# Two heads on separate 64-row halves of TensorE in both score passes of an attention kernel, with three PSUM bank pairs filled in turn

**Trace summary.** How to read it: one execution, slowest core, us unless ns; L and a number is a source line. 1 busy time by engine, 2 the same in 40 slices (tenths; PEclk the granted TensorE clock), 3 DMA queues, 4 the chain that set the end, 5 groups by cost and what they waited for, 6 DMA issues and landing times. The chain is left out here.

```text
span 1731.9 us, 36415 instructions
## 1 busy us (share of the span) xinstructions
PE 1637.7 (95%) x11990; PEld 1022.1 (59%) x11990; DVE 1154.7 (67%) x1676; ACT 1110.6 (64%) x2280; POOL 174.2 (10%) x326
## 2 busy tenths in 40 slices
PE   6799799999999997899999999999999999999995
PEld 4455333333333334377777777777777777777774
DVE  4988877777777743766666666666666666666634
ACT  2455377777777761576676676666666766667662
POOL 4533300000000002000000000000000000000000
PEclk9999799999999997699999999999999999999997
DMA  4278811111111102110001001000110001001000
GB/s 136 103 191 198 204 53 45 44 44 44 44 44 44 44 9 72 46 26 22 18 26 26 21 18 26 26 20 20 26 26 22 18 26 27 21 18 30 5 2 16
DMA packets 73450, 80.11 MB, mean 46 GB/s; under 512 B 22468, under 2 KB 60664, under 8 KB 73336
## 3 DMA queue, kind: packets, MB, share of 16 engines
q1 hardware_dynamic: 73336, 78.39, 17.3%
HBM read 49.76 MB, written 28.59 MB: 45 GB/s over the span
## 5 line engine op out<-in xcount | busy, mean ns | idle before, releaser
L1027 ACT ACTIVATE pe<-ps_t 128x512 f32<-128x512 f32 x1040 | 607.7, 600 | 343.3 <-PE ps_t L926 340.2
L1080 DVE TENSOR_REDUCE mx<-ps_x 128x1 f32<-128x797 f32 (+1 forms) x320 | 316.4, 989 | 276.4 <-PE ps_x L882 274.7
L926 PE MATMUL ps_t<-qb,kb 98*128 98x512 bf16 x1040 | 402.2, 388 | 18.4 <-issue 15.6
L1080 DVE TENSOR_REDUCE mx<-ps_y 128x1 f32<-128x796 f32 (+1 forms) x320 | 315.0, 984 | 101.8 <-PE ps_y L882 101.6
L1094 DVE TENSOR_TENSOR pl<-pe,ph 128x1024 f16<-128x1024 f32 (+1 forms) x280 | 320.9, 1146 | 70.0 <-ACT ph L1031 66.5
L961 PE MATMUL ps_v<-eh,ph 128*128 128x269 f16 x1040 | 292.6, 281 | 0.0
L962 PE MATMUL ps_v<-el,ph 128*128 128x269 f16 x1040 | 292.5, 281 | 0.0
L963 PE MATMUL ps_v<-eh,pl 128*128 128x269 f16 x1040 | 291.9, 281 | 0.0
L961 PE MATMUL ps_n<-eh,ph 128*128 128x269 f16 x1040 | 289.8, 279 | 0.0
L962 PE MATMUL ps_n<-el,ph 128*128 128x269 f16 x1040 | 289.8, 279 | 0.0
L963 PE MATMUL ps_n<-eh,pl 128*128 128x269 f16 x1040 | 289.2, 278 | 0.0
(11 more groups left out here) (298 smaller groups left out, 1459.3 us busy)
## 6 DMA issues: line engine op xcount, KB each, us to landing
v_cols<-vcut SPq DMA_DIRECT2D x4, 1690.0 KB, 15.2
vb<-v_cols SPq DMA_DIRECT2D x40, 169.0 KB, 2.3
e<-in_ctx SPq DMA_DIRECT2D x4, 1536.0 KB
kb<-k_parts SPq DMA_DIRECT2D x80, 74.9 KB
kb<-k_parts SPq DMA_DIRECT2D x80, 74.7 KB
k_parts<-kp SPq DMA_DIRECT2D x12, 400.0 KB
vb<-v_cols SPq DMA_DIRECT2D x40, 117.0 KB, 2.0
kb<-k_parts SPq DMA_DIRECT2D x80, 49.9 KB
```

The lines of the kernel that those rows point to most:

```text
L926: pe.matmul(tile_bank(o, t), kb[0:KROWS + 2, n, t * P:(t + 1) * P], qb[0:KROWS + 2, n, :], start=True, stop=True).then_inc(st_made, 1)
L1027: nc.scalar.activation(pe32[:, 0 if layer else o % 2, t, :], tile_bank(o, t), ACT.Exp, scale=SCALE).then_inc(exp_done, 1)
L1080: nc.vector.tensor_reduce(mx[:, (o + d) % 2, c:c + 1], src, AX.X, ALU.max).then_inc(chunk_max, 1)
```

**Starting point.**

| what | us |
|---|---|
| median of three runs | 1736.09 (1730.18 to 1741.64) |
| the profiled execution: its span | 1731.9 |
| TensorE busy | 1637.7 (95%) |
| weight loads busy | 1022.1 (59%) |
| VectorE busy | 1154.7 (67%) |
| ScalarE busy | 1110.6 (64%) |
| GpSimd busy | 174.2 (10%) |

**Reference program.**

```python
def layer0(hidden, ctx, bbox):               # 1593 text keys + 8 image tokens
    q, k, v = heads(hidden @ w_q), heads(text @ w_k), heads(text @ w_v)
    out_text = softmax(q @ k.T / sqrt(8)) @ v
    out_ip = softmax(q @ k_ip.T / sqrt(8) + mask_ip(bbox)) @ v_ip
    return (out_text + out_ip) @ w_out + b_out + hidden

def layer1(hidden, ctx, spatial):            # 1597 text keys + 4 image tokens
    probs = softmax(q @ k.T / sqrt(8))
    text_out = probs @ v
    sem = l2norm(probs @ ctx_text) @ l2norm(ctx_ip).T       # 256 wide
    ip_out = (softmax(q @ k_ip.T / sqrt(8) + 0.5 * sem) * spatial) @ v_ip
    return (text_out + ip_out) @ W_out + b_out + hidden

out = layer1(layer0(x, ctx, bbox), ctx, spatial)
```

**Patch.** The rows of the second head move from row 48 to row 64 of the query and key tiles, and each head has its own two rows for the maxima ahead of its 48 rows, so both passes contract 50 rows; the query tile is no longer block-diagonal and half as wide. In the first pass over a pair, the two maxima rows are zero. Each matmul of a score pass becomes one per head, on the rows of its half, into its own bank of a two-bank tile. The maxima of a chunk now cover 400 keys of both heads, and an exponential covers two key tiles of both heads (one tile in the seventh). The tiles ps_x, ps_y and ps_t are filled in turn, 15 fills a step, exponents and maxima alternating; the units of layer 1 stand in five blocks between the fills.

```diff
-KROWS = 96
+HALF = 64
+MROWS = 2
 K_RUNS = ((0, 3), (3, 2), (5, 1))
...
-            qb=sbuf("qb", [P, RING, 2 * S], BF16),
-CHUNK_AT = ({0: (1, 3), 2: (1, 4), 3: (1, 5), 5: (1, 6), 7: (1, 7), 8: (2, 0), 10: (2, 1), 11: (2, 2)},
-            {0: (1, 1), 2: (1, 2), 3: (1, 3), 5: (1, 4), 6: (1, 5), 8: (1, 6), 9: (1, 7), 11: (2, 0)})
-PRODUCTS_AT = {1: (0, 1), 2: (2, 3), 4: (4, 5), 7: (6, 7), 9: (8, 9), 10: (10, 11), 12: (12,)}
+FILLS = 15
+EXP_AT = {0: 0, 2: 1, 4: 2, 6: 3, 8: 4, 10: 5, 12: 6}
+MAX_AT = {1: 0, 3: 1, 5: 2, 7: 3, 9: 4, 11: 5, 13: 6, 14: 7}
+GROUPS = ((0, 1), (2, 3), (4, 5), (6, 7), (8, 9), (12,), (10, 11))
+GROUP_OF = {t: k for k, tiles in enumerate(GROUPS) for t in tiles}
+TURN_AT = 5
+AHEAD = 3
+QUARTER = 400
+PRODUCTS_AFTER = {2: (0, 1), 4: (2, 3), 6: (4, 5), 8: (6, 7), 10: (8, 9), 12: (10, 11), 13: (12,)}
+UNITS_AFTER = {2: (0, 10), 5: (10, 21), 8: (21, 31), 11: (31, 42), 14: (42, 52)}
+UNIT_OUT_AFTER = {2: 0, 4: 1, 5: 2}
+def max_chunk(j):
+    return (1, 8 - AHEAD + j) if j < AHEAD else (2, j - AHEAD)
...
+            r0 = HALF * i + MROWS + DH * j
             sp.dma_start(K["kb"][r0:r0 + DH * parts, n, 0:TXT[layer]], src).then_inc(loaded, 16)
     if first:
-        sp.wait_ge(L["sent"][0], 16 * 6)
     for i in range(2):
-        src = QS[bass.ds(2 * (k + o // B) + i, 1), :, :, o % B, :].rearrange("h j d q -> (h j d) q")
+        sp.dma_start(K["qb"][HALF * i:HALF * i + KROWS, n, :], src).then_inc(loaded, 16)
...
+        def scores_bank(p):
+            return (ps_x, ps_y, ps_t)[p % 3]
+        def maxima_bank(i):
+            return scores_bank(10)[HALF * i:HALF * i + MROWS, 0, S:2 * S]
...
+                def freed_by_exp(k, o, p):
+                    s = 4 * k + o + (p - 3) // FILLS
+                    at_least(pe, exp_done, NE * s + EXP_AT[(p - 3) % FILLS] + 1)
+                def freed_by_max(k, o, p):
+                    s = 4 * k + o + (p - 3) // FILLS
+                    made = 8 * (s + 2) - AHEAD + MAX_AT[(p - 3) % FILLS] + 1
+                    at_least(pe, chunk_max, min(made, 8 * G) if isinstance(s, int) else made)
+                def scores(k, o, p):
+                    d, c = max_chunk(MAX_AT[p])
+                    if not has(k, o, d):
                         return
-                    s, n = 4 * k + o + 1, (o + 1) % RING
-                    hh, e = c // 2, c % 2
+                    s, n = 4 * k + o + d, (o + d) % RING
+                    h, e = c // 4, c % 4
                     if c == 0:
-                        pe.wait_ge(kq_loaded[n], 128 * uses(k, o + 1, RING))
-                    at_least(pe, chunk_max, 8 * s + c - 1)
-                    ps = (ps_x, ps_y)[c % 2]
-                    k0, k1 = (0, CUT[0]) if e == 0 else (CUT[0], NV)
-                    for a in range(k0, k1, 512):
-                        z = min(a + 512, k1)
-                        last = pe.matmul(ps[:, (a - k0) // 512, 0:z - a], qb[0:KROWS, n, hh * P:(hh + 1) * P],
-                                         kb[0:KROWS, n, a:z], start=True, stop=True)
+                        pe.wait_ge(kq_loaded[n], 128 * uses(k, o + d, RING))
+                    if (p - 3) % FILLS in MAX_AT:
+                        freed_by_max(k, o, p)
+                    else:
+                        freed_by_exp(k, o, p)
+                    if not has(k, o, 0):
+                        at_least(pe, chunk_max, 8 * s + c - 1)
+                    if p == 13 and has(k, o, 1):
+                        pe.wait_ge(m_rows, 4 * k + o + 2)
+                    a, z = e * QUARTER, min((e + 1) * QUARTER, NV)
+                    for i in range(2):
+                        rows = slice(HALF * i, HALF * i + KROWS)
+                        last = pe.matmul(scores_bank(p)[:, i, 0:z - a], qb[rows, n, h * P:(h + 1) * P], kb[rows, n, a:z], start=True, stop=True)
                     last.then_inc(chunk_made, 1)
...
                     for hh in range(4):
-                        last = pe.matmul(maxima_bank(o)[:, hh * P:(hh + 1) * P], mp[:, (o + 1) % 2, hh, :], K["identb"][:],
+                        i, h = hh // NH, hh % NH
+                        last = pe.matmul(maxima_bank(i)[:, h * P:(h + 1) * P], mp[:, (o + 1) % 2, hh, :], K["identb"][:],
...
+                    for a, t in enumerate(GROUPS[EXP_AT[p]]):
+                        for i in range(2):
+                            rows = slice(HALF * i, HALF * i + KROWS)
+                            last = pe.matmul(scores_bank(p)[:, i, a * S:(a + 1) * S], kb[rows, n, t * P:(t + 1) * P], qb[rows, n, :],
+                                             start=True, stop=True)
+                    last.then_inc(st_made, 1)
...
                 def step(k, o):
-                    for t in range(NT):
-                        if t == MAX_AT:
+                    for p in range(FILLS):
+                        if p == 9:
                             turn_max(k, o)
-                        exponents(k, o, t)
-                        if t in CHUNK_AT[layer]:
-                            d, c = CHUNK_AT[layer][t]
-                            scores(k, o + d - 1, c)
-                        if t == 6:
+                        if p in EXP_AT:
+                            exponents(k, o, p)
+                        else:
+                            scores(k, o, p)
+                        if p == 6:
                             turn_result(k, o)
-                        if t in PRODUCTS_AT:
-                            products(k, o, PRODUCTS_AT[t])
-                        if layer and has(k, o, -1):
-                            for q in range(4 * t, 4 * t + 4):
+                        if p in PRODUCTS_AFTER:
+                            products(k, o, PRODUCTS_AFTER[p])
+                        if layer and p in UNITS_AFTER and has(k, o, -1):
+                            for q in range(*UNITS_AFTER[p]):
                                 unit(k, o, q)
...
+                    for p, e in EXP_AT.items():
+                        if e == TURN_AT and has(k, o, 1):
                             act.wait_ge(m_turned, s + 2)
-                            nc.scalar.copy(qb[KROWS:KROWS + 2, (o + 1) % RING, :], maxima_bank(o)).then_inc(m_rows, 1)
+                            if has(k, o, 0):
+                                act.wait_ge(st_made, NE * s + e + 1)
+                            for i in range(2):
+                                last = nc.scalar.copy(qb[HALF * i:HALF * i + MROWS, (o + 1) % RING, :], maxima_bank(i))
+                            last.then_inc(m_rows, 1)
...
+                            act.wait_ge(st_made, NE * s + e + 1)
+                            if layer and (not isinstance(s, int) or s >= 1):
+                                act.wait_ge(low_done, NE * (s - 1) + e + 1)
+                            t0, w = GROUPS[e][0], len(GROUPS[e])
+                            dst = pe32[:, 0 if layer else o % 2, t0:t0 + w, :].rearrange("p t (i q) -> p t i q", i=2)
+                            src = scores_bank(p)[:, :, 0:w * S].rearrange("p i (t q) -> p t i q", t=w)
+                            nc.scalar.activation(dst, src, ACT.Exp, scale=SCALE).then_inc(exp_done, 1)
+                            if layer:
+                                act.wait_ge(exp_done, NE * s + e + 1)
+                                nc.scalar.copy(ph[:, o % 2, t0:t0 + w, :], pe32[:, 0, t0:t0 + w, :]).then_inc(half_done, 1)
+                        if e in UNIT_OUT_AFTER:
+                            unit_out(-1, UNIT_OUT_AFTER[e])
...
+                        w = min(QUARTER, NV - QUARTER * (c % 4))
+                        nc.vector.tensor_reduce(mx[:, (o + d) % 2, c, :], scores_bank(p)[:, :, 0:w], AX.X, ALU.max).then_inc(chunk_max, 1)
...
+                        if p in MAX_AT:
+                            chunk(p)
+                        elif p:
+                            low(EXP_AT[p] - 1)
+                    low(NE - 1)
...
```

More of the change, by code:

```diff
@@ L48 @@
 RING = 4
-KROWS = 96
+HALF = 64
+MROWS = 2
+KROWS = MROWS + 48
 Q_PART = (0, 0, 0, 1, 1, 2)
@@ L69, in build @@
         KS = [nc.dram_tensor(f"k_parts_{l}", [H, B, 3, DH, NK], BF16).ap() for l in range(2)]
-        QS = [nc.dram_tensor(f"q_parts_{l}", [H, 6, DH, B, S], BF16).ap() for l in range(2)]
+        QS = [nc.dram_tensor(f"q_parts_{l}", [H, KROWS, B, S], BF16).ap() for l in range(2)]
         VS = [nc.dram_tensor("v_cols_0", [PAIRS, B, P, NT, 2 * VW[0]], F32).ap(),
@@ L90, in build @@
             kb=sbuf("kb", [P, RING, NPAD], BF16),
-            qb=sbuf("qb", [P, RING, 2 * S], BF16),
+            qb=sbuf("qb", [P, RING, S], BF16), no_max=sbuf("no_max", [MROWS * H, U * P], BF16),
         )
@@ L151, in load_pair @@
             src = KS[bass.ds(2 * (k + o // B) + i, 1), o % B, 0:parts, :, 0:TXT[layer]].rearrange("h j d k -> (h j d) k")
-            r0 = 48 * i + DH * j
+            r0 = HALF * i + MROWS + DH * j
             sp.dma_start(K["kb"][r0:r0 + DH * parts, n, 0:TXT[layer]], src).then_inc(loaded, 16)
     if first:
-        sp.wait_ge(L["sent"][0], 16 * 6)
```

(103 more changed lines are left out.)

**Outcome.** The kernel now needs 5.5% less time.

The kernel takes 1640.05 us (median of four runs, 1637.5 to 1642.34) against 1733.34 us before (median of four runs; the 1736.09 us ahead is that of the first three): a ratio of 0.945 with a 95% interval of 0.942 to 0.948, 93 us less. The forecast was 1608 us in a range of 1560 to 1685.

The account below looks back on a forecast made before the run. The prediction took TensorE to bound both attention stages. From 1736 us it took 88 us for layer 1 (40 pairs at 2.2 us) and 40 us for layer 0, giving 1608 us, range 1560 to 1685.

Parts of the forecast that it names:

- Half of 13,044 score columns goes, 2.9 us a pair of layer 1: Layer 1 scores: two heads side by side on row halves stream 6,522 fewer columns, 0.447 ns each, worth 2.9 us a pair.
- 0.7 us a pair are given back to weight loads and waits for ScalarE: Layer 1: twice as many score weight loads, and waits for ScalarE's exponentials and cast between product bursts, cost 0.7 us a pair.
- Layer 0 falls by 1.0 us a pair, 40 us in all: Layer 0 attention: TensorE falls well below its readers, and a pair goes from 10.7 to 9.7 us, saving 40 us.
- estimate of 1.04 us for the wider exponential: Layer 0, ScalarE: an exponential of 1024 elements takes 1.04 us, so seven take 6.8 us where thirteen took 7.8.
- three banks in strict turn would not keep both readers full: Layer 0: three banks refilled in strict turn leave VectorE and ScalarE partly idle, so a pair takes 9.7 us.
- Nothing outside the attention changes: Stretches outside both attentions: no term in the prediction, whose sum took off only 88 us and 40 us.
- The way to slower: the halves run one after the other, 1790 us: Both layers: no column saved; twice the loads and the strict turn add 1.3 us a pair, 1790 us; chance of slower 0.08.

**Why the prediction was right, and where its sizes were off.**

The main cause of the 93 us is that the matmuls of the two heads, on separate 64-row halves, stream through TensorE side by side, so a pair of heads needs half the score columns: two matmuls of 400 columns take 0.17 us, where they take 0.34 one after the other. Two runs show what that is worth. With the same schedule, but both heads' matmuls on the same half, a pair of layer 1 took 24.81 us at full clock in place of 22.06. With the same schedule and every score matmul over the rows of both halves, so that none can run beside another, a pair took 23.89 us in layer 1 and 11.38 in layer 0 (9.99 with the pairing), and the kernel 1750.12 us, 1.1% more than the kernel before. The other parts of the change, three bank pairs in turn and wider exponentials, therefore gave next to nothing by themselves: 0.15 us a pair in layer 1 (23.89 against 24.04), and in layer 0 a loss of 0.67 (11.38 against 10.71). Whether the pairing would have gained as much in the old schedule was not tried.

Step by step:

- *Half of 13,044 score columns goes, 2.9 us a pair of layer 1.* Right in mechanism, a little too large. With both heads on one half the pair took 2.75 us more, which is 6,522 columns at 2.4 GHz (2.72 us). The forecast gave every column 0.447 ns, the mean 24.6 us divided by all columns. That mean takes in time that has nothing to do with score columns, such as a gap of 2 to 4 us once in four pairs (inside the loop the period is 24.04 us); the columns that went cost 0.42 ns each.
- *0.7 us a pair are given back to weight loads and waits for ScalarE.* The term was near in size by luck, and wrong in cause. Weight loads cost nothing that the timeline shows (four matmuls, each with its own weights, in 0.23 us), and no fill of a score bank in layer 1 waited for a reader. What was given back is the change between half-array scores and the products of layer 1, which use the whole array: the scores stand in five blocks between the products, and each block costs about 0.19 us beyond its columns, 0.95 us a pair. With fifteen blocks in place of five a pair took 2.13 us more, 0.21 a block; with scores over the rows of both halves the gaps at the ends of a block were gone. The Trainium skill, "TensorEngine Tiling (Array Packing)", section "Key Properties", says that "Changing tiling mode (not just tile) drains the TensorE"; the trace agrees, with 0.09 to 0.1 us at each change. The net was 1.98 us a pair, where 2.2 were forecast: 2.75 less 0.95, and some 0.15 that the new schedule gave. Over the layer it was 73.3 us, where 88 were forecast; 40 times 1.98 are 79, and the rest lies in the gap once in four pairs (eight of them took 25.2 us in place of 21.9) and at the ends of the layer.
- *Layer 0 falls by 1.0 us a pair, 40 us in all.* It fell by 0.72 us a pair, 27.7 us in all. The estimate of 1.04 us for the wider exponential was good (1.024). That three banks in strict turn would not keep both readers full was right too, but the sum missed that groups of layer 0's products, 0.55 us each, stand in TensorE's list between two fills and hold the later one. With one of seven groups moved to a place where TensorE idled anyway, a pair took 9.63 us and the kernel 1621.65 us, 18 us less. How much the other six groups hold back was not tried.
- *Nothing outside the attention changes.* The forecast had no term for it. The stretch between the layers took 6.6 us more, with the granted clock falling from 1.00 to 0.50 at 6 us into the close in place of 17; and the end 3.1 us more. Why the clock fell sooner stays open, and part of it may differ from one execution to the next: with fifteen blocks in layer 1, and so with the same layer 0 and the same close, the stretch took 52.7 us, where it was 56.2 after the change and 49.6 before.
- *The way to slower: the halves run one after the other, 1790 us.* They do not. Had they, the price would have depended on the clock: 1750 us where rows of both halves are at work and the clock stays full, 2122 us on one half alone.

The sum of the forecast was 128 us, 35 too many: 15 in layer 1, 12 in layer 0, and some 10 between and behind the layers, less 2 before them.

**What to carry to other kernels.**

Where a contraction fits into one 64-row half (50 rows here), two independent matmuls on the two halves of the array, each into its own bank, took the time of one, and that alone carried the change. Price it as the columns saved at the engine's rate, less about 0.2 us for each block that changes from whole-array to half-array work and back, and gather such matmuls in few blocks. Once TensorE is no longer the limit, look at what stands ahead of each fill in its list: a product group moved into one of its idle gaps gave 18 us here. Before work is taken from TensorE, look at the granted clock, since less work can run longer.

**What the hardware showed that was not expected.**

- Work left out made the kernel slower. With four of seven product groups of layer 0 left out, the granted clock was 0.57 to 0.64 there in place of 1.00, and the kernel took 1707.5 us in place of 1640.
- TensorE can be busy without a break and stay at its lower level: with all scores on one half of the rows, it entered layer 0 at a granted clock of 0.50 (1.2 GHz), as the other kernels did, but it did not rise; it was busy 200.00 of 200 us at 0.50, and a pair took 19.6 us. With rows of both halves in each matmul, the same number of matmuls and columns ran at 1.00, at 11.38 us a pair.
- A change between whole-array and half-array matmuls costs 0.09 to 0.1 us each way, though nothing else waits there. In layer 0 the kernel before shows as much where its 512-column scores give way to products on 32-column groups: 0.31 us from start to start (414.30 to 414.61 us of its trace), where two such scores are 0.23 apart.
